# A graph layer and a mixture of experts on one core: W2's places in SBUF, the place of ranks and slots, the order of the first expert products and of the row gathers

### Which function is being tuned?

```python
xn = layernorm(x)
beta = xn @ wn
sums = segment_sum(beta[dst], src, num_segments=N)
counts = segment_sum(ones(E), src, num_segments=N)
x = x + xn @ wc + sums / counts[:, None] + bias
t = layernorm(x)
probs = softmax(t @ Wr + br)
G, idx = max(probs, -1), argmax(probs, -1)
h = relu(t @ W1[idx] + b1[idx])          # each node by its own expert
x = x + G[:, None] * (h @ W2[idx] + b2[idx])
```

### What does the change do?

W2's eight experts lie at other columns: one tile `w2x` now holds, in this order, the copy w1s, W2 and the rows X, and beta takes its first columns. Four of W2's experts, not five, are then under beta; three others are loaded ahead of the edge stage's end, the last after four rows of blocks are stored, and the four late ones as soon as the passes over beta have left their columns (`sums_half`, `sums_late`, `sums_done`). Of W1 four experts, not one, are loaded after the ring. The copy for the first pair goes into w2s's place, so that the copies of the first two pairs don't share a buffer.

In `last_sums` the first ranks and slots move inside the second and third pass. The first pair's row is gathered into a place of its own, and xs_norm of the first two pairs stands earlier on VectorE. The two `up` products 0 and 1 follow one another, in two banks, with the turns, routers and joins of blocks 8 and 9 between their chunks; the last ranks stand behind up(1), the last slots inside up(2). On GpSimd only the gathers up to the seventh pair stand ahead of the first result's store, and each later one behind a result's store. On VectorE the pairs' experts are worked out ahead of the nodes' places.

```diff
--- before.py
+++ after.py
...
@@ -162,15 +162,21 @@
         OH = P + WC
+        W = KC * H
         with nc.sbuf_tensor("beta", [P, 2, NT, H], f32r) as beta:
-            with nc.sbuf_tensor("ring", [P, TPC, OH], bf16) as ring:
-                with nc.sbuf_tensor("lists", [P, 4 * ETP], f32) as lists:
-                    pass
-
-
-        W1_LATE = -(-(2 * NT * H + 4 * ETP + TPC * OH // 2 - NEXP * KC * H) // (KC * H))
-        W2_LATE = -(-2 * NT * H // (KC * H))
-        w2_sb = sb("w2_sb", [P, NEXP * KC * H], f32)
+            pass
+        W2_LATE = -(-2 * NT * H // W) - 1
+        w2x = sb("w2x", [P, NEXP * W + NT * ROW], f32)
+        w1s = w2x[:, 0:W]
+        w2_sb = w2x[:, W:W + NEXP * W]
+        xrow = w2x[:, NEXP * W:NEXP * W + NT * ROW]
+        X = xrow.rearrange("p (i c) -> p i c", i=NT)
+
+
+        with nc.sbuf_tensor("ring", [P, TPC, OH], bf16) as ring:
+            with nc.sbuf_tensor("lists", [P, 4 * ETP], f32) as lists:
+                pass
+        W1_LATE = -(-(4 * ETP + TPC * OH // 2) // W)
         w1_sb = sb("w1_sb", [P, NEXP * KC * H], f32)
@@ -181,7 +187,8 @@
         mid = sb("mid", [P, NT * NS // 2 + 2 * KC * H], f32)
-        rows = mid[:, 0:(R - R1) * ROW].rearrange("p (j c) -> p j c", j=R - R1)
+        first_row = mid[:, 0:ROW]
+        rows = mid[:, ROW:(R - R1 + 1) * ROW].rearrange("p (j c) -> p j c", j=R - R1)
@@ -191,13 +198,9 @@
-        xrow = sb("xrow", [P, NT * ROW], f32)
-        X = xrow[:, :].rearrange("p (i c) -> p i c", i=NT)
-
         xT = sb("xT", [P, KC * P], f32)
-        w1s = xrow[:, ROW:ROW + KC * H]
-        w2s = xrow[:, ROW + KC * H:ROW + 2 * KC * H]
-        b2_even = xrow[:, ROW + 2 * KC * H:ROW + 2 * KC * H + H]
+        w2s = xrow[:, 4 * ROW:4 * ROW + W]
+        b2_even = X[:, NT - 2, 0:H]
         spare_row = sb("spare_row", [P, ROW], f32)
...
@@ -335,7 +338,7 @@
         b2_got = [sem(f"b2_got{b}") for b in range(2)]
-        rows_got = [sem(f"rows_got{j}") for j in range(AHEAD)]
+        rows_got = [sem(f"rows_got{j}") for j in range(R)]
@@ -358,7 +361,15 @@
-            return X[:, 0, :] if j == 0 else carved_row if j == 1 else spare_row[:, :] if j == 2 else rows[:, j - R1, :]
+            return first_row if j == 0 else carved_row if j == 1 else spare_row[:, :] if j == 2 else rows[:, j - R1, :]
+
+        def up_bank(j):
+
+            return bankA[1] if isinstance(j, int) and j == 1 else bankB
+
+        def xT_of(j, par):
+
+            return second_xT if isinstance(j, int) and j == 1 else (bias_b, xT)[par][:, :]
@@ -397,31 +408,38 @@
                 sp.dma_start(w1v[:, e], W1[e].rearrange("(k p) n -> p k n", p=P)).then_inc(s("w1_loaded"), 16)
+
+            def load_w2(e):
+                sp.dma_start(w2v[:, e], W2[e].rearrange("(k p) n -> p k n", p=P)).then_inc(s("w2_loaded"), 16)
+            for e in range(W2_LATE, NEXP - 1):
+                load_w2(e)
             sp.wait_ge(s("tiles_done"), NT * NG)
...
                     sp.dma_start(w1v[:, e], W1[e].rearrange("(k p) n -> p k n", p=P)).then_inc(s("w1_loaded"), 16)
-                for e in range(W2_LATE, NEXP):
-                    sp.dma_start(w2v[:, e], W2[e].rearrange("(k p) n -> p k n", p=P)).then_inc(s("w2_loaded"), 16)
+
+            def load_last():
+
+                sp.wait_ge(s("first_rows"), 64)
+                load_w2(NEXP - 1)
             sp.wait_ge(s("flag_ready"), 1)
             slow = sp.value_load(flag_i[0:1, 0:1], min_val=0, max_val=1 << 30)
-
-            def load_w2(e):
-                sp.dma_start(w2v[:, e], W2[e].rearrange("(k p) n -> p k n", p=P)).then_inc(s("w2_loaded"), 16)
             def rest():
...
                 after_ring()
+                load_last()
                 sp.wait_ge(s("sums_half"), 1)
-                for e in range(NT * H // (KC * H)):
-                    load_w2(e)
+                load_w2(0)
+                sp.wait_ge(s("sums_late"), 1)
+                load_w2(1)
+                load_w2(2)
                 sp.wait_ge(s("sums_done"), NT)
-                for e in range(NT * H // (KC * H), W2_LATE):
-                    load_w2(e)
+                load_w2(3)
                 rest()
...
@@ -489,23 +508,26 @@
                                             bounds_check=last_node, oob_is_err=False).then_inc(s("y_stored"), 16)
-                pool.wait_ge(s("rows_stored"), 16 * FIRST)
+                pool.wait_ge(s("first_rows"), 64)
+                pool.wait_ge(s("rows_stored"), 64)
                 pool.wait_ge(s("nodes_ready"), 1)
                 for j in range(R1):
                     gather_rows(j)
-                pool.wait_ge(s("last_rows"), 16 * (NT - FIRST))
+                pool.wait_ge(s("last_rows"), 32)
                 pool.wait_ge(s("nodes_ready"), 2)
-                for j in range(R1, AHEAD):
+                for j in range(R1, R1 + 2):
                     gather_rows(j)
                 pool.wait_ge(s("exp_rows"), 4)
                 for j in range(2):
                     gather_b2(j)
-                for j in range(AHEAD, R):
+                for j in range(R1 + 2, R1 + LEAD):
                     gather_rows(j)
...
                         gather_b2(j + 2)
+                    if j + R1 + LEAD < R:
+                        gather_rows(j + R1 + LEAD)
@@ -645,20 +667,34 @@
-            def second_norm(i, stored="rows_stored"):
+            def root2(i):
                 act.wait_ge(s("var2_ready"), i + 1)
                 nc.scalar.activation(std2[:, :], mv2[:, 1:2], ACT.Sqrt, bias=eps[:, 0:1]).then_inc(s("std2_ready"), 1)
+            def keep_x1(i):
+
+                act.wait_ge(s("var2_ready"), i + 1)
                 nc.scalar.copy(X[:, bass.ds(i, 1), 0:H].squeeze(1), part[:, :]).then_inc(s("x1_kept"), 1)
+
+            def xT2_copy(i):
                 act.wait_ge(s("xn2_turned"), i + 1)
                 wait_for(act, s("parts_done"), i)
                 nc.scalar.copy(xT[:, :], bankT[:, :]).then_inc(s("xT2_ready"), 1)
+
+            def store_rows(i, stored):
+
                 act.wait_ge(s("x1_kept"), i + 1)
...
+            def second_norm(i, stored):
+                root2(i)
+                keep_x1(i)
+                xT2_copy(i)
+                store_rows(i, stored)
+
             def parts_copy(i):
...
@@ -689,24 +725,35 @@
                     own = [expert_of(2 * j + h) for h in range(2)]
-                    wait_for(act, s("h_done"), j)
-                    n = KC * H // 2 if j == 1 else KC * H
-                    nc.scalar.copy(w1s[:, 0:n], w1_sb[:, bass.ds(own[1] * (KC * H), n)]).then_inc(s("w1s_ready"), 1)
+                    if j >= 2:
+                        act.wait_ge(s("h_done"), j)
+                    nc.scalar.copy(w2s if j == 0 else w1s, w1_sb[:, bass.ds(own[1] * W, W)]).then_inc(s("w1s_ready"), 1)
                     return own
-                act.wait_ge(s("rows_stored"), 16 * FIRST)
+                act.wait_ge(s("first_rows"), 64)
+                act.wait_ge(s("rows_stored"), 64)
                 act.wait_ge(s("w1_loaded"), 16 * NEXP)
                 act.wait_ge(s("experts_ready"), 1)
                 own = w1_copy(0)
                 if fast:
-                    second_norm(NT - 2, "last_rows")
+                    act.wait_ge(s("sums_half"), 1)
+                later = w1_copy(1)
+                if fast:
+                    root2(NT - 2)
+                    keep_x1(NT - 2)
+                act.wait_ge(s("bias_added"), NT)
                 xs_evac(0)
                 if fast:
+                    root2(NT - 1)
+                    xT2_copy(NT - 2)
+                    store_rows(NT - 2, "last_rows")
                     parts_copy(NT - 2)
-                    second_norm(NT - 1, "last_rows")
+                    keep_x1(NT - 1)
+                    xT2_copy(NT - 1)
+                    store_rows(NT - 1, "last_rows")
+                xs_evac(1)
+                if fast:
                     parts_copy(NT - 1)
-                later = w1_copy(1)
-                xs_evac(1)
                 relu(0, own).then_inc(s("hT_ready"), 1)
@@ -732,20 +779,18 @@
                         parts_copy(i - 1)
-                    second_norm(i, "rows_stored" if i < FIRST else "last_rows")
+                    second_norm(i, "first_rows" if i < 4 else "rows_stored")
                 for i in range(NT - 2):
...
             with act.Else():
-                second_norm(0)
+                second_norm(0, "first_rows")
                 parts_copy(0)
-                with act.Fori(1, FIRST) as i:
-                    second_norm(i)
-                    parts_copy(i)
-                with act.Fori(FIRST, NT) as i:
-                    second_norm(i, "last_rows")
-                    parts_copy(i)
+                for i0, i1, stored in ((1, 4, "first_rows"), (4, NT - 2, "rows_stored"), (NT - 2, NT, "last_rows")):
+                    with act.Fori(i0, i1) as i:
+                        second_norm(i, stored)
+                        parts_copy(i)
                 rest(False)
@@ -997,15 +1042,27 @@
```

(126 more changed lines are left out.)

### What does the profiler show before the change?

One profiled execution on the slowest core, in us unless ns is written; L12 is line 12 of the kernel. 1 busy time (PEld: TensorE's weight loads), 2 busy tenths in 40 slices (PEclk: granted clock), 3 DMA queues, 4 the chain that ended last, 5 costly groups with the idle time before them and its releaser, 6 DMA issues.

```text
span 340.3 us, 7392 instructions
## 1 busy us (share of the span) xinstructions
PE 315.0 (93%) x2014; PEld 175.0 (51%) x2015; DVE 222.2 (65%) x826; ACT 195.4 (57%) x545; POOL 68.8 (20%) x67
## 2 busy tenths in 40 slices
PE   8999999999999999899999949966989999999990
PEld 3557566576666657677777623332233344333330
DVE  4999999999999961656566663674164444444340
ACT  3979879789789877553444233652244444555520
POOL 1210000000000006700000120067553323333321
PEclk9999999999999999999999998999899999999997
DMA  7930099200000000860101695036622112111110
GB/s 222 371 101 0 9 364 387 106 0 0 0 0 0 1 0 2 303 255 33 63 33 62 216 364 194 0 91 185 193 100 77 52 53 62 52 62 47 60 53 5
DMA packets 16922, 35.54 MB, mean 104 GB/s; under 512 B 1798, under 2 KB 2602, under 8 KB 16894
## 3 DMA queue, kind: packets, MB, share of 16 engines
q1 hardware_dynamic: 11694, 21.77, 18.1%
q0 software_dynamic: 3616, 10.61, 10.4%
q10 hardware_dynamic: 1584, 2.84, 2.3%
HBM read 30.01 MB, written 6.30 MB: 107 GB/s over the span
## 4 chain that ended last, share of the span: by engine, by line
PE 69%; DVE 8%; POOL 5%; issue 5%; DMA 3%; POOLq 0%; ACT 0%; DVEq 0%; ACTq 0%
PE bankB L1532 13%; PE bankA L1415 13%; PE bankA L1532 10%; PE bankA L1352 8%; PE bankB L1377 7%; PE bankC L1396 7%; POOL mid L475 4%; DVE ring L839 2%; PE bankC L1561 2%; DMA xrow<-node_rows,node_i 2%; PE bankT L1523 2%; PE bankR L1335 1%; PE bankT L1442 1%; DMA result<-mid,out_i 1%; PE bankR L1450 1%
## 5 line engine op out<-in xcount | busy, mean ns | idle before, releaser
L839 DVE TENSOR_SCALAR ring<-tabs,lists 128x280 bf16<-128x280 f16 x330 | 79.3, 283 | 1.1
L557 ACT ACTIVATE ring<-tabs,lane_half 128x128 bf16<-128x128 f16 x208 | 65.8, 394 | 0.1
L1415 PE MATMUL bankA<-beta,lhs 128*128 128x512 f32 x200 | 53.4, 406 | 0.0
L1532 PE MATMUL bankA<-w_sb,part 128*64 x112 | 50.4, 593 | 0.3 <-issue 0.3
L1534 PE MATMUL bankA<-xrow,part 128*64 128x512 f32 x112 | 50.5, 592 | 0.0
L1352 PE MATMUL bankA<-ring 128*128 128x280 bf16 (+27 forms) x603 | 46.3, 229 | 0.7 <-DVE ring L839 0.5
L685 ACT ACTIVATE part<-bankC,b1T 128x64 f32<-128x64 f32 x112 | 24.6, 328 | 35.0 <-PE bankC L1561 34.1
L694 ACT COPY xrow<-w_sb 128x2048 f32 (+1 forms) x14 | 25.8, 1841 | 32.5 <-PE bankB L1534 26.4
L1352 PEld LDWEIGHTS bankA<-ring 128*128 128x128 bf16 x603 | 40.2, 97 | 3.9 <-DVE ring L839 1.2
L1415 PEld LDWEIGHTS bankA<-beta,lhs 128*128 128x128 f32 x200 | 35.3, 188 | 6.3 <-issue 0.2
L1377 PE MATMUL bankB<-w_graph,xT 128*128 128x512 f32 x80 | 37.0, 605 | 0.0
(11 more groups left out here) (219 smaller groups left out, 444.1 us busy)
## 6 DMA issues: line engine op xcount, KB each, us to landing
w_sb<-in_L_ffn_W SPq DMA_DIRECT2D x16, 1024.0 KB, 10.9
node_rows<-xrow ACTq DMA_DIRECT2D x10, 257.0 KB, 3.1
xrow<-in_x SPq DMA_DIRECT2D x9, 256.0 KB, 8.0
w_graph<-in_L_gnn_wn SPq DMA_DIRECT2D x4, 256.0 KB, 4.7
w_graph<-in_L_gnn_wc SPq DMA_DIRECT2D x1, 1024.0 KB, 7.5
tabs<-tables POOLq DMA_DIRECT2D x1, 380.0 KB, 6.8
bias_b<-in_L_gnn_bias POOLq DMA_DIRECT2D x1, 256.0 KB, 4.7
result<-mid,out_i POOLq DMA_INDIRECT x14, 3.5
```

Of the source, the lines that this page charges most:

```text
L557: last = nc.scalar.activation(ring[:, r, 0:P], iota16[:, 0:P], ACT.Sign, scale=-1.0, bias=lane_half[:, bass.ds(i * TPC + r, 1)])
L839: last = V.tensor_scalar(ring[:, r, P:OH], iota16[:, :], key[:, bass.ds(i * TPC + r, 1)], 1.0 if r in on_act else 2.0, ALU.is_equal, ALU.mult)
L1415: last = mm(bankA[par][:, :], lhs[:, par, d, :], beta[:, a, d, :], start=d == 0 and a == 0, stop=True, skip_group_check=True)
L1532: mm(bank[0:U, :], tokens[:, c * P:c * P + U], own[:, bass.ds(at + c * H, H)], start=c == 0, stop=c == KC - 1, skip_group_check=True)
```

### How fast was the old version?

| | |
|---|---|
| time, median of 3 | 342.37 us (341.76 to 343.61) |
| the profiled execution's own time | 342.19 us |
| its span | 340.3 us |
| TensorE matmul busy | 315.0 us, 93% of the span |
| VectorE, ScalarE, GpSimd busy | 222.2, 195.4, 68.8 us |
| TensorE in the chain that ended last | 69% |
| issue, VectorE, GpSimd, DMA in it | 5%, 8%, 5%, 3% |
| moved by DMA | 35.54 MB, mean 104 GB/s |

### Faster or slower?

Faster: a run takes 3.0% less time than it did.

The changed kernel takes 332.2 us (median of 4, 331.12 to 332.51), the kernel before 342.15 us; the ratio is 0.9701, with a 95% interval of 0.9667 to 0.9735. The profiled execution took 332.23 us with a span of 330.4 us.

The account below looks back on a forecast made before the run. The prediction took chains of waits that leave TensorE short of work, not TensorE itself, as the bound. Its sum was 342.4 - 15 (gains on the chain) + 2.5 (TensorE idle time staying) = 329.9, forecast 330 us, range 326 to 335.5.

Parts of the forecast that it names:

- a gain of 15 us on the chain: Both stretches ahead of the loop: about 6 us from sooner last ranks and slots plus 9 us from fewer gathers.
- What bounds that stretch: From 192 to 250: chains of waits leave TensorE short of 12.1 us of work in four windows; TensorE itself does not bind.
- The first up product at about 200 and not 204.2: First stretch: eighth block's router and join moved inside the product, ranks and slots 2 us sooner; 4 us gained.
- the last ranks and slots would come 6 us sooner: First stretch: the second up product right behind the first keeps TensorE filled; last ranks and slots about 6 us sooner in all.
- seven gathers fewer, at 1.3 us each, take 9 us off the chain: Second stretch, GpSimd from 231.0 to 241.9: seven gathers fewer ahead of the first result's store, 9 us off this chain.
- idle time that would stay at the row gathered for the fourth pair: On TensorE: 2 to 3 us of idle time stay at the fourth pair's gathered row and the gates.
- The allowance of 2 to 3 us: TensorE then limits: 2 to 3 us of its idle time stay, entered in the sum as 2.5 us added back.
- the four windows that the prediction counted: TensorE lacks 4.8 us of work in 192 to 204, 2.7 in 222 to 230, 3.0 in 230 to 240, 1.6 in 240 to 250.
- The way to the slower side: Gathers' wait and two W1 copies on ScalarE put last ranks and slots back 10 us or more: 345 us; slower, chance 0.03.
- W2's loads would still press on the first gathers: At the first row gathers: W2's loads still press on them; no separate size given.

### Why the time came out as predicted, and which steps missed

The main cause: two edits behind the last slots, which work only together. Seven row gathers for later pairs stood ahead of the first result's store on GpSimd, and on TensorE two products, down(1) and up(3), stood behind turns (transposes) of rows that they don't use. With these two changed in the kernel before and nothing else, it took 335.1 us, 7.0 us less (4.3 to 8.6 by the interval); all else in the change is worth the other 2.9 us (332.2), which is as uncertain.

| in the kernel before | products' order old | new |
|---|---|---|
| gathers' order old | 342.1 | 344.1 |
| new | 341.5 | 335.1 |

| in the changed kernel | products' order old | new |
|---|---|---|
| gathers' order old | not run | 340.8 |
| new | 339.4 | 332.2 |

The prediction was 330 us with a range of 326 to 335.5, by a gain of 15 us on the chain less 2.5 us that TensorE would keep. The measured 332.2 us lies inside. Step by step:

- What bounds that stretch: waits, not TensorE's work. Right. From 192 to the start of the loop over the later pairs TensorE lacked 13.4 us of work before and lacks 5.4 us after, and the loop behind took 91.2 and 91.6 us, unchanged, as predicted.
- The first up product at about 200 and not 204.2. Right, and it came at 198.8: the first slots were 2.5 us sooner, and the router and the join of the eighth block no longer stood ahead of the product.
- That the last ranks and slots would come 6 us sooner by that. Wrong in size: the last ranks came 3.6 us sooner and the nodes' places of the last slots 2.1 us. The router, turn and join that left the place ahead of the product came back between its chunks, and then TensorE waited 1.6 us for VectorE's copy of W2 for pair 0, which stood behind a choice of experts whose input TensorE works out between the chunks of the second up product:

```profile
214.68 0.64 PE L1581 MATMUL bankA<-w2x,part 128*64 x1 [1.61 <-DVE w2x L1144]
```

  With that copy alone moved ahead of the choice the kernel took 330.9 us and the product behind it started 2.1 us sooner. The last slots, too, now stand behind down(0) and the first chunk of the third up product: VectorE had their input ready at 218.1, and they start at 219.8.
- That seven gathers fewer, at 1.3 us each, take 9 us off the chain to the first result's store. This is the step that failed as a reason. The gathers held the store only as long as they outlasted the result: in the profile before the result was ready at 238.2 and the store was issued at 241.9, 3.7 us. With the gathers' order alone changed the kernel took 341.5 us, 0.6 us less; GpSimd then waited 7.66 us for the result. The 9.3 us by which the store did come sooner needed the result 5.9 us sooner as well.
- The products' order on TensorE had no term in the sum, though the diff shows it. In the profile before, TensorE waits 2.4 and 2.8 us ahead of the turns of pairs 3 and 4, each with a ready product queued behind. With that order alone changed the kernel took 344.1 us, 2 us more: the result was sooner, the store was not, and TensorE waited 8.6 us in one piece. In the changed kernel putting this order back cost 7.2 us, and putting the gathers back 8.6 us. The prediction looked for idle time that would stay at the row gathered for the fourth pair (pair 3). The 2.4 us before its turn were not the row's doing alone: VectorE's norm of pair 3 stood in an unbroken queue of other work, mostly for the gates (223.1 to 228.3).
- The allowance of 2 to 3 us for idle time that TensorE would keep. Too small as idle time: TensorE keeps 4.1 us in the four windows that the prediction counted, and 5.4 us in all up to the loop. As a term of the sum it did not show: of the 10.3 us won by the start of the loop, 9.9 reach the end. Those 10.3 us are 2.1 up to the last slots and 8.2 behind them, not 6 and 9, and of the 9 the gathers alone could give at most 3.7. The products' order, which was left out, supplied most of what they could not, and the 2.5 us taken off for TensorE covered about half of the 4.7 us still missing to 15. So it is in part luck that 330 came within 2.2 us of the time: only some terms of the sum held.
- The way to the slower side, that the wait for the eighth block's row and the two W1 copies would put the last ranks and slots back. It did not come: the first gather was issued 2.5 us sooner, and the last ranks came 3.6 us sooner.
- That W2's loads would still press on the first gathers. The trace fits that: the first pair's gather takes 5.0 us to land in the changed kernel, with the DMA engines 0.98 busy from 192 to 204, where the median gather takes 3.6 us; before it took 5.6 us. In the changed kernel TensorE waits for no load of W2; with VectorE's first copy moved ahead, VectorE waits until 208.8 for the last one, when the change needs it only at 213.3. What W2's new places are worth alone was not tried; the 2.9 us of the front hold it, the ranks, the slots and the two up products together.

A second-order term lies in the clock. Behind seven of the eight waits of 2.35 to 9.15 us that these profiles show between 192 and 262, TensorE's granted clock falls from its full 2.4 GHz to half, 1.2 GHz. The first steps of the next up or down product (a pair of matmuls of 512 columns side by side in each) are then 0.85 us apart and not 0.43: two to five steps, in most cases 1.3 to 1.7 us in all. In the profile before, the waits of 2.4 and 2.8 us and one such stretch make 6.9 us, near the 7.0 us that the two edits gave together. The Trainium skill (TensorE: Matmul & The Clock Gate, HAM oscillation) describes this for a loop that waits for a DMA ahead of each tile and then starts it at half clock; the traces here agree in that one matmul takes 1.06 us behind such a wait and 0.59 us otherwise.

The store that the second result waits for takes 4.0 us in the profile before from its issue until `y_out` is free. After, it is 3.1 us from the first store's issue at 232.53 to the second result:

```profile
235.68 0.75 DVE L1137 SCALAR_TENSOR_TENSOR mid<-bankA,gate_s,mid 128x512 f32<-128x512 f32 x1 [2.77 <-DMA result<-mid,out_i]
```

The store behind it takes 3.6 us. The Trainium skill (DMA: Bandwidth & Descriptors, Anatomy of one DMA — SWDGE (gpsimd) path) puts about 2 us of a DMA down to a fixed part, mostly the receipt of the last write. No run here splits the 3.1 to 4.0 us.

### What carries over to other kernels?

Where two engines each have work queued ahead of what the other needs, price the two edits as a pair: take from the trace when each of the two would be ready, and count for an edit at most the difference to the later one (here 3.7 us, not 9; measured alone it was 0.6). Read the order of each in-order queue in the diff, not only what is moved between stages: an item that waits, with a ready and independent item behind it, can be worth its whole wait, and on TensorE the stretch at half clock that follows. It is worth that only where nothing else holds the chain: alone, this order cost 2 us here. When something starts 5 us sooner, look for the next engine's queue that gives the start back before counting it at the end.

### What did the runs show of the hardware?

- A wait of the same kind and nearly the same length was followed by a half clock in one kernel's profile and not in another's: behind a wait of 2.36 us down(1) ran at full clock in the kernel before, behind one of 2.35 us it began at half with the gathers' order alone changed (1.11 and 1.06 us for its first matmuls, not 0.64 and 0.59). In the changed kernel itself the first up product starts at half clock, 0.86 granted over 192 to 204, though TensorE had waited only 1.5 and 0.3 us there, with filler products around; with the gathers put back, which changes nothing there, the same stretch ran at 1.00. With VectorE's copy moved ahead, half clock came behind waits of 1.6 and 0.5 us (the first steps of up(4), 1.06 us each).
- Executions of one kernel differ in this too, and the longer ones have the lower mean clock: with the gathers' order alone changed 338.2 us at 0.988 and 343.1 us at 0.967, with both orders changed 334.2 us at 0.994 and 338.2 us at 0.973. The kernels with long waits spread over 2.4 to 4.9 us in ten executions, but the one with both orders changed, whose longest wait behind the last slots is 0.9 us, spread over 4.0 us in four. So the spread is not tied to long waits alone.
- An indirect gather of 128 rows of about 2 KB costs GpSimd 1.0 us as a rule, 1.3 to 2.0 us now and then, and the next follows 0.3 us later. The first one after a pause of some 25 us took 1.8 to 1.9 us, the first one after a pause of some 50 us 1.1 us.
